# A block-wise epilogue with tokens on partitions behind an attention phase, with centring and projection folded into the router's and the experts' weights

### What is the reference?

```python
t = _to_tokens(x)                                   # x: output of the state-space layer, (8, 1024, 64)
t = t + _L1_attn_ref(_ln_t(t), w_attn, w_proj)      # causal attention, out @ w_proj
t = t + _L1_ffn_ref(_ln_t(t), router_w, router_b, expert_w, expert_b)
def _ln_t(v, eps=1e-05):
    return (v - jnp.mean(v, -1, keepdims=True)) / jnp.sqrt(jnp.var(v, -1, keepdims=True) + eps)
def _L1_ffn_ref(x, router_w, router_b, expert_w, expert_b):
    router_probs = jax.nn.softmax(x @ router_w + router_b, axis=-1)
    top_p, top_i = jax.lax.top_k(router_probs, 2)
    top_p = top_p / jnp.sum(top_p, axis=-1, keepdims=True)
    expert_out = jnp.einsum('bnd,edc->bnec', x, expert_w) + expert_b
    gathered = jnp.take_along_axis(expert_out, top_i[..., None], axis=2)
    return jnp.einsum('bnk,bnkc->bnc', top_p, gathered)
```

### Which lines change?

The tasks of the epilogue are now the same nine for every block, in slots at fixed distances behind its last value product. The tokens are on partitions throughout. The first half of x1 (the residual input) and the transposed attention output lie above each other in one tile, `both` (64 + 64 rows; the second half's x1 rows are written there by GpSimd, the first half's moved by a DMA, `x1_moved`), so that one matmul gives residual plus projection and, through folded weights, the logits before the variance scaling; another gives the experts' outputs. The folded weights are made once, on the chip, ahead of attention. The variance comes from bn_stats on VectorE and a power on GpSimd; the experts' biases are added through a transpose of the kept gates and a small matmul. The last block's expert product has PSUM bank 4 for itself. The output is stored by block, tokens by channels, and the host transposes it (a layout change, no arithmetic).

```diff
-EPILOGUES = ((0, 1, 2, 3), (4, 5), (6, 7))
-GATE_PARTS = 2
-STEPS = {'heads': 1, 'attn_t': 1, 'centre': 1, 'variance': 2, 'router': 1, 'project': 1, 'expert': 1}
+EPILOGUE = (("heads", 0), ("attn_t", 1), ("mix", 2), ("logits", 3), ("rank", 4), ("expert", 5), ("kept_t", 5), ("bias", 6),
+            ("send", 9))
...
+        tasks += [(done[i] + HEADS_LAG + lag, kind, i) for kind, lag in EPILOGUE]
...
SyncE:
+                sp.wait_ge(x1_ready, 1)
+                sp.dma_start(both[C:P, half_of(0)], both[0:C, half_of(1)]).then_inc(x1_moved, 16)
...
+                        elif kind == "send":
+                            sp.wait_ge(combined, n + 1)
+                            sp.dma_start(out[block(i), :], out_sb[:, n % 2, :]).then_inc(stored[n % 2], 16)
...
GpSimd:
+                            pool.wait_ge(row_known, n + 1)
+                            pool.tensor_tensor(row_rstd[:, n % 2, :], row_mv[:, n % 2, 1:2], minus_half[:, :], ALU.pow)\
+                                .then_inc(row_rooted, 1)
...
ScalarE:
-                            act.activation(ln_sq[rows, cols], ps[rows, 7, cols], ACT.Square).then_inc(squared2, 1)
-                            act.copy(cen2[rows, cols], ps[rows, 7, cols]).then_inc(misc_emptied, 1)
...
+                            act.copy(both[0:C, block(arg)], ps[0:C, 7, 0:P]).then_inc(misc_emptied, 1)
+                        elif kind == "mix":
...
+                            act.copy(mixed[:, n % 2, :], ps[:, 7, 0:MIX_W]).then_inc(misc_emptied, 1)
+                        elif kind == "logits":
...
+                            act.activation(gate_e[:, n % 2, 0, :], logits[:, n % 2, :], ACT.Exp, bias=neg_top[:, n % 2, :])\
                                .then_inc(gate_exped, 1)
+                        elif kind == "kept_t":
+                            act.copy(kept_t[:, ORDER.index(arg) % 2, :], ps[0:E, 7, 0:P]).then_inc(misc_emptied, 1)
...
VectorE, once:
+                dve.wait_ge(weights_mixing, 1)
+                dve.tensor_copy(w_centred[:, :], ps[:, 0, :]).then_inc(weights_mixed, 1)
+                dve.tensor_copy(w_mix[:, C:MIX_W], ps[:, 2, 0:E]).then_inc(weights_mixed, 1)
+                dve.tensor_copy(w_mix[:, 0:C], w_late("w_mix")).then_inc(weights_mixed, 1)
+                dve.wait_ge(weights_mixing, 2)
+                dve.tensor_copy(w_centred[0:C, :], ps[0:C, 1, :]).then_inc(weights_mixed, 1)
+                dve.tensor_copy(w_mix[0:C, C:MIX_W], ps[0:C, 3, 0:E]).then_inc(weights_mixed, 1)
VectorE, for each block:
+                def row_statistics(n):
+                    then(dve.bn_stats(row_stats[:, :], mixed[:, n % 2, 0:C]))
+                    then(dve.bn_aggr(row_mv[:, n % 2, :], row_stats[:, :]))
+                    dve.tensor_scalar(row_mv[:, n % 2, 1:2], row_mv[:, n % 2, 1:2], LN_EPS, None, ALU.add)\
+                       .then_inc(row_known, 1)
+                def make_logits(n):
+                    dve.wait_ge(row_rooted, n + 1)
+                    then(dve.scalar_tensor_tensor(logits[:, n % 2, :], mixed[:, n % 2, C:MIX_W], row_rstd[:, n % 2, :],
+                                                  w_late("b_router"), ALU.mult, ALU.add))
+                    dve.tensor_reduce(neg_top[:, n % 2, :], logits[:, n % 2, :], AX.X, ALU.max, negate=True)\
+                       .then_inc(logits_ready, 1)
+                def rank_experts(n):
...
+                    dve.wait_ge(gate_exped, n + 1)
+                    then(dve.tensor_tensor(more, ex.unsqueeze(1).to_broadcast([P, E, E]),
+                                           ex.unsqueeze(2).to_broadcast([P, E, E]), ALU.subtract))
+                    then(dve.tensor_tensor(before, more, w_late("ties").rearrange("p (e f) -> p e f", e=E), ALU.is_gt))
+                    then(dve.tensor_reduce(gate_rank[:, :], before, AX.X, ALU.add))
+                    dve.scalar_tensor_tensor(kept, gate_rank[:, :], 2.0, ex, ALU.is_lt, ALU.mult).then_inc(ranked, 1)
...
+                def mix_experts(n):
...
+                    ins = dve.tensor_tensor(moe[:, n % 2, :, :], experts, kept.unsqueeze(1).to_broadcast([P, C, E]),
+                                            ALU.mult)
...
+                    then(dve.tensor_reduce(moe_sum[:, :], moe[:, n % 2, :, :], AX.X, ALU.add))
+                    then(dve.tensor_reduce(gate_m[:, 0, :], kept, AX.X, ALU.add))
+                    then(dve.reciprocal(gate_m[:, 1, :], gate_m[:, 0, :]))
+                def finish_rows(n):
+                    ins = dve.scalar_tensor_tensor(moe_biased[:, :], moe_sum[:, :], row_rstd[:, n % 2, :], ps[:, 7, 0:C],
+                                                   ALU.mult, ALU.add)
...
+                    dve.scalar_tensor_tensor(out_sb[:, n % 2, :], moe_biased[:, :], gate_m[:, 1, :], mixed[:, n % 2, 0:C],
+                                             ALU.mult, ALU.add).then_inc(combined, 1)
...
TensorE, once (ahead of the attention):
-                for h in range(NH):
-                    last = pe.matmul(ps[0:C, 2, rows_of(h)], w_late("w_proj_t", C), w_late("centre", C)[:, 0:C],
-                                     start=True, stop=True)
-                last.then_inc(proj_ps, 1)
...
-                keep_warm(WARM[4], 0)
+                for h in range(NH):
+                    centre = w_late("centre", C)[:, 0:C]
+                    pe.matmul(ps[rows_of(h), 0, :], centre, w_late("w_expert", C), start=True, stop=True)
+                    last = pe.matmul(ps[rows_of(h), 2, 0:E], centre, w_late("w_router", C), start=True, stop=True)
+                last.then_inc(weights_mixing, 1)
+                keep_warm(10, 4)
+                pe.wait_ge(weights_mixed, 2)
+                pe.matmul(ps[0:C, 1, :], w_late("w_proj_t", C), w_centred[0:C, :], start=True, stop=True)
+                pe.matmul(ps[0:C, 3, 0:E], w_late("w_proj_t", C), w_mix[0:C, C:MIX_W], start=True, stop=True)\
+                  .then_inc(weights_mixing, 1)
+                keep_warm(WARM[4] - 10, 4)
TensorE, for each block (the tasks "centre", "variance", "router", "project", "expert", "out" of a group go):
+                    elif kind == "mix":
...
+                        last = pe.matmul(bank[:, 0:MIX_W], both[:, block(arg)], w_mix[:, :], start=True, stop=True)
+                    elif kind == "expert":
+                        last = pe.matmul(bank, both[:, block(arg)], w_centred[:, :], start=True, stop=True)
+                    elif kind == "kept_t":
+                        n = ORDER.index(arg)
+                        pe.wait_ge(ranked, n + 1)
+                        last = pe.transpose(bank[0:E, 0:P], gate_e[:, n % 2, 1, :], ident)
+                    else:
+                        last = pe.matmul(bank[:, 0:C], kept_t[:, ORDER.index(arg) % 2, :], w_late("b_expert", E),
                                          start=True, stop=True)
...
+                        if task == ("expert", LAST):
+                            pe.wait_ge(maxed, len(MAX_UNITS))
+                            pe.matmul(ps[:, expert_bank(LAST), :], both[:, block(LAST)], w_centred[:, :],
+                                      start=True, stop=True).then_inc(last_experts, 1)
```

More of the change, by code:

```diff
@@ L37 @@
 QUAD = 4
-K1 = C + 32
+MIX_W = C + E
 KQ = 9 * DH
@@ L133 @@
 SLOTS = attention_slots()
-MISC_ORDER = [task for _, _, _, tasks in SLOTS for task in tasks if task[0] != "gates"]
+MISC_ORDER = [task for _, _, _, tasks in SLOTS for task in tasks
+              if task[0] not in ("logits", "rank", "send") and task != ("expert", ORDER[-1])]
 MAXIMA_ORDER = [arg for kind, arg in MISC_ORDER if kind == "maxima"]
-EXPERT_ORDER = [arg for kind, arg in MISC_ORDER if kind == "expert"]
-LAST_GROUP = len(EPILOGUES) - 1
+LAST = ORDER[-1]
 def build_program():
@@ L237, in build_program @@
         attn = sb("attn", [P, 2, C])
[L238 to L243, removed]
+        mixed = sb("mixed", [P, 2, MIX_W])
+        row_stats = sb("row_stats", [P, 6])
+        row_mv = sb("row_mv", [P, 2, 2])
+        row_rstd = sb("row_rstd", [P, 2, 1])
+        logits = sb("logits", [P, 2, E])
+        neg_top = sb("neg_top", [P, 2, 1])
+        gate_e = sb("gate_e", [P, 2, 2, E])
+        gate_m = sb("gate_m", [P, 2, 1])
+        gate_pairs = sb("gate_pairs", [P, 2, E, E])
+        gate_rank = sb("gate_rank", [P, E])
+        kept_t = sb("kept_t", [E, 2, P])
+        moe_sum = sb("moe_sum", [P, C])
+        moe_biased = sb("moe_biased", [P, C])
+        out_sb = sb("out_sb", [P, 2, C])
         def w_early(name, rows=P):
@@ L626, in _ @@
                     for kind, arg in tasks:
-                        if kind in ("maxima", "attn_t", "centre", "variance"):
+                        if kind in ("maxima", "attn_t", "mix", "kept_t"):
                             act.wait_ge(misc_filled, misc_number(kind, arg) + 1)
@@ L632, in _ @@
                         elif kind == "attn_t":
-                            act.copy(attn_t[:, block(arg)], ps[0:C, 7, 0:P]).then_inc(misc_emptied, 1)
-                        elif kind == "centre":
```

(49 more changed lines are left out.)

147 lines of the change are left out of this document (49 added, 98 removed).

### Where does the old version spend its time?

How to read it: one execution, slowest core, us unless ns; L and a number is a source line. 1 busy time by engine, 2 the same in 40 slices (tenths; PEclk the granted TensorE clock), 3 DMA queues, 4 the chain that set the end, 5 groups by cost and what they waited for, 6 DMA issues and landing times.

```text
span 248.7 us, 4559 instructions; the slowest of 8 cores (239.6 to 248.7 us)
## 1 busy us (share of the span) xinstructions
PE 190.7 (77%) x1392; PEld 95.3 (38%) x1392; DVE 144.5 (58%) x246; ACT 107.2 (43%) x173; POOL 81.3 (33%) x105
## 2 busy tenths in 40 slices
PE   4893898679798778960967987997799787795681
PEld 1230333223232223620535655645365355463221
DVE  3039879999999551200685884846478941350043
ACT  2047687958765024400013553555243346653200
POOL 0640889969999522300114311200300110100000
PEclk9996799999999999996597997999569999999555
DMA  4700000000000000548700000000000001000000
GB/s 92 237 21 0 1 1 1 3 0 0 3 0 0 3 0 1 185 108 154 146 3 3 5 4 2 3 2 4 0 4 2 0 3 27 3 0 13 0 1 11
DMA packets 5583, 6.50 MB, mean 26 GB/s; under 512 B 920, under 2 KB 4856, under 8 KB 5560
## 3 DMA queue, kind: packets, MB, share of 16 engines
q1 hardware_dynamic: 5224, 5.77, 9.8%
q10 hardware_dynamic: 336, 0.44, 0.6%
HBM read 4.58 MB, written 1.62 MB: 25 GB/s over the span
## 4 chain that ended last, share of the span: by engine, by line
PE 41%; DVE 17%; issue 15%; ACT 11%; DMA 9%; POOL 3%; DVEq 1%; SPq 1%; ACTq 1%; POOLq 0%
PE ps L1073 7%; PE ps L1109 6%; PE ps L1091 6%; DVE state L748 5%; ACT state L610 4%; DMA k_stack<-qk_dram 3%; DVE part_max L814 3%; DMA spare<-biases_in 2%; DVE ps L733 2%; PE ps L1164 2%; PE ps L924 2%; POOL read L446 2%; PE ps L1077 1%; PE ps L1143 1%; PE ps L934 1%
## 5 line engine op out<-in xcount | busy, mean ns | idle before, releaser
L814 DVE TENSOR_REDUCE part_max<-ps 128x4 f32<-128x512 f32 x72 | 47.8, 687 | 30.5 <-PE ps L1077 24.6
L610 ACT ACTIVATE state<-ps 128x1024 f32<-128x1024 f32 x36 | 36.6, 1023 | 31.2 <-PE ps L1091 31.0
L1073 PE MATMUL ps<-k_stack,state 128*128 128x512 bf16 (+3 forms) x104 | 33.1, 355 | 15.3 <-DMA k_stack<-qk_dram 8.5
L446 POOL TENSOR_TENSOR read<-state,c_sb 128x512 f32<-128x512 f32 x28 | 35.6, 1285 | 13.8 <-DVE state L748 13.8
L987 PE MATMUL ps<-read,early 128*128 128x512 f32 x64 | 32.8, 596 | 1.0 <-POOL read L446 0.4
L496 POOL TENSOR_SCALAR_AFFINE_SELECT state<-state 128x1024 f32<-128x1024 f32 x8 | 8.7, 1092 | 66.0 <-ACT state L610 66.0
L1091 PE MATMUL ps<-state,k_stack 128*128 128x128 bf16 x288 | 24.4, 234 | 1.1 <-ACT state L610 0.6
L1109 PE MATMUL ps<-state,v_aug 128*32 128x128 f32 x576 | 22.6, 285 | 3.0 <-ACT state L610 1.9
L1091 PEld LDWEIGHTS ps<-state,k_stack 128*128 128x128 bf16 x288 | 20.1, 106 | 8.2 <-issue 6.6
L1073 PEld LDWEIGHTS ps<-k_stack,state 128*128 128x128 bf16 x104 | 11.3, 109 | 28.5 <-issue 27.2
L969 PE MATMUL ps<-bc_parts,pick 128*128 128x512 bf16 x32 | 12.8, 401 | 11.4 <-DVE state L748 9.3
(11 more groups left out here) (166 smaller groups left out, 263.5 us busy)
## 6 DMA issues: line engine op xcount, KB each, us to landing
state<-qk_dram SPq DMA_DIRECT2D x6, 192.0 KB
k_stack<-qk_dram SPq DMA_DIRECT2D x6, 192.0 KB
qk_dram<-parts_home SPq DMA_DIRECT2D x4, 256.0 KB, 2.3
late<-late_in SPq DMA_DIRECT2D x1, 837.0 KB, 4.7
early<-early_in SPq DMA_DIRECT2D x1, 272.0 KB, 4.1
xs<-xs_in ACTq DMA_DIRECT2D x1, 256.0 KB, 4.2
x_halves<-x_halves_in SPq DMA_DIRECT2D x1, 256.0 KB, 5.0
qk_dram<-bc_rest SPq DMA_DIRECT2D x2, 128.0 KB, 2.3
```

The costliest lines, as they stand in the source:

```text
L446: pool.tensor_tensor(read[:, k % READS, :], state[:, k, :], c_sb[:, k % COPIES, :], ALU.mult)\
L610: act.activation(probs[:, e % PROBS].rearrange("p h q -> p (h q)"), scores, ACT.Exp, scale=SCALE)\
L814: dve.tensor_reduce(part_max[:, first[0], first[1]:first[1] + 4], ps[:, 4 + n % 2, :].rearrange("p (b k) -> p b k", b=4), AX.X, ALU.max)\
L1073: last = pe.matmul(bank[:, at * P:(at + run) * P], q_stack[:, h, block(i)], k_stack[:, h, j * P:(j + run) * P], start=True, stop=not diagonal)
```

### How fast was the old version?

| what | value |
|---|---|
| median of 3 runs | 249.65 us (249.34 to 251.71) |
| profiled execution | 250.24 us |
| span of the slowest core (core 1) | 248.7 us |
| spans of the cores | 239.6 to 248.7 us |
| busy: TensorE, VectorE, ScalarE, GpSimd | 77%, 58%, 43%, 33% |
| chain that ended last: TensorE, VectorE, issue, ScalarE, DMA | 41%, 17%, 15%, 11%, 9% |

### What happened to the run time?

Slower: a run takes 7.5% more time than it did.

The changed kernel takes 269.08 us (median of four runs, 266.07 to 271.21), the kernel before 250.25 us (249.34 to 251.71): ratio 1.0755, 95% interval 1.0665 to 1.0846. It is slower by 18.8 us. The profiled execution took 268.97 us, with a span of 267.4 us on the slowest core (core 7).

The account below looks back on a forecast made before the run. The prediction took a chain of dependent steps, not a busy engine, to bound the kernel where the change acts. 249.65 - 9.4 (tail) + 1.5 (loss ahead of it) = 241.8 us, 8 times in 10 between 237.5 and 247.5.

Parts of the forecast that it names:

- The tail: Behind block 7's transposed attention output at 229.64 us: 7.3 us of dependent steps instead of 16.7, giving back 9.4 us.
- The stretch ahead of the tail: Up to 227 us, TensorE 76 to 81% busy: waits show only in part, 1.5 us net loss.
- VectorE's additional work: Ahead of the tail: about 15 us more of small steps and gaps, mostly where VectorE is 57% busy.
- The order inside the slots: In each block TensorE and ScalarE wait for VectorE; at bank 7 TensorE stands about 1 us, some 7 in all.
- TensorE's saving: Ahead of the tail: products lost, some 10 us in blocks 0 to 5, four small ones gained; about 4 us less.
- a falling clock: Late slots: clock drops with gaps, adds 2 us; with in-order waits ends at 252 us; slower by over 1%: 0.05.

### Why was the prediction wrong?

The change forecast at 241.8 us took 269.08, slower by 18.8 us where 8 us of gain were expected. Point by point:

**The tail: right, a little too large.** The prediction priced what is left behind the attention output of block 7 by its dependent steps: 7.3 us instead of 16.7, a gain of 9.4. Measured: 8.36 us instead of 16.72, a gain of 8.4. The steps were the right ones. The mixing product and its copy took 1.5 us where 1.0 was put, the power on GpSimd and the exponential on ScalarE with their handovers 1.3 where 0.9 was put.

**The stretch ahead of the tail: this step failed.** It was put at 1.5 us of net loss and lost 27.5 us, net all of it while the row maxima run: they start at 119.6 us (119.3 before) and end 27.8 us later. From 132 us to the last row maximum TensorE was without work for 26.6 us instead of 9.0, and busy 10.2 us longer at a granted clock of 0.79 instead of 0.88. Three parts of the term were wrong.

*VectorE's additional work was taken as hidden, because VectorE was 57% busy.* That is the main error. The 57% is a mean over 190 to 210 us of the kernel before, a stretch that mixes two stages: up to 200.7 us, where the last row maximum has been reduced, VectorE was busy for 10.05 of 10.7 us, behind it for 1.3 of 9.3. Over the row maxima from 132 us on it was busy for 70% (47.90 of 68.70 us), and TensorE for 87%. And the idle time that is left there isn't simply free. The row maxima tie two engines together: TensorE fills two PSUM banks, and may fill the next only when VectorE has reduced one. Part of the idle time of an engine in such an exchange is the time in which it waits for the other, and work put ahead of the next reduction delays the reduction and then TensorE. The kernel before, given 63 small steps (19.6 us busy) that nobody waits for, took 265.89 instead of 249.75 us; TensorE's waits for the row maxima rose from 6.1 to 15.9 us, and up to the last of them 12.6 us were lost at a clock no lower than before (0.92 against 0.88). The amount was put too low as well: the forecast had about 15 us of steps and gaps, and VectorE was busy 14.3 us longer up to the last value product, with 69 instructions more; with about 0.1 us between two steps that is an estimate of 21 us.

*The order inside the slots was seen in one place only.* The prediction named the transpose of the kept gates (10.3 us of waits for the emptying of bank 7, some 7 forecast) and missed a second one as dear: GpSimd's new power stands ahead of its splitting of the row maxima in the same slot, and waits for TensorE's product, ScalarE's copy and three VectorE steps; TensorE stood up to 3.6 us at the maxima's transpose, 9.4 us behind GpSimd and 3.3 behind VectorE in all. These waits add up to about what TensorE was without work for in addition, but taking them away gave back only about half: with the maxima first in their slot the kernel took 261.21 us, with the gates' transpose one slot later as well 258.62, and TensorE's wait for the reductions of the row maxima rose from 4.2 us (6.1 in the kernel before) to 8.6. TensorE met the late VectorE at its next task. A list of waits isn't a list of savings.

*TensorE's saving was there, and the clock took more than it.* About 4 us less busy time were forecast. Behind the row maxima, at a clock of 1.00 in both kernels, TensorE was busy 3.0 us less; with the chain of small steps left out in seven blocks, at a clock of 0.93 (0.91 in the kernel before), it was busy for 77.2 instead of 81.5 us from 132 us to the last value product. In the changed kernel it was busy 7.2 us more, with as many matmuls, at a clock of 0.83. The prediction named a falling clock as a risk of 2 us, in a course of things that ended at 252 us.

**The main cause, stated outright.** Per block the change puts a chain of small VectorE steps, with answers from ScalarE and GpSimd in between, into the slots where VectorE and TensorE exchange row maxima. Without this chain in seven of the eight blocks, and with the two moves in the order of tasks, the kernel took 242.82 us. Taken apart by the ratios to the kernel before, each measured beside its own runs of it (1.0755, 1.0341, 1.0127, 0.9749), the order in the slots cost 10.3 us, the answers in the chain 5.3 us (all steps kept, but on constants), and the 77 steps themselves 9.4 us; by the medians it is 10.5, 8.6 and 7.2 us. The intervals are 2 to 3 us to either side, so the sum of the last two, about 15 us, is shown, and its division isn't. One profiled execution of each kernel agrees: from the first row maximum to the last it is 108.2 us in the changed kernel, 99.9 with the two moves, 94.5 without the answers, 86.3 without the chain, and 80.7 in the kernel before. The terms aren't independent: moving the gates' transpose alone gave 4.0 us by the ratios where 8 were expected, and taking only 35 of the steps away gave 1.6 us (3.7 by the medians), which the intervals don't separate from none.

That the kernel without the chain comes within 1.0 us of the forecast is in part luck. It leaves out the ranking of the experts in seven blocks, which the kernel before does in groups; its row maxima still take 5.6 us longer than in the kernel before, and the stretch behind them 4.7 us less.

**The clock.** It isn't needed for the loss: 12.6 us were lost by extra steps at a clock no lower. It takes its share in the changed kernel, and it can take more: with the epilogues of seven blocks put off behind the maxima, the time from the first maximum to the last was 25.8 us less than with the two moves alone, but the rest ran at 0.59 and the kernel took 266.02 us. Why the clock falls stays open, and more idle time doesn't explain it by itself: up to the last row maximum TensorE was without work for 22.1 us with the extra steps in the kernel before, at 0.92, and for 22.6 us in the changed kernel with the two moves, at 0.82. What the put-off order would take at full clock wasn't tried and stays open too.

**Small steps have a fixed price.** In the trace of the changed kernel, the means of one in ns:

```profile
L812 DVE TENSOR_REDUCE part_max<-ps 128x4 f32<-128x512 f32 x66 | 43.9, 687 | 20.8 <-PE ps L1081 10.7 <-PE ps L1085 8.2 <-DVE gate_e L863 0.7
...
L876 DVE TENSOR_REDUCE moe_sum<-state 128x64 f32<-128x512 f32 x8 | 5.5, 685 | 0.8
...
L877 DVE TENSOR_REDUCE gate_m<-gate_e 128x1 f32<-128x8 f32 x8 | 1.3, 161 | 0.8
```

A reduction of 8 columns out of SBUF takes 161 ns and one of 512 columns 685 ns: 64 times the columns for 4.3 times the time, and about 0.1 us stand between one dependent step and the next. By block instead of by group, the gates' steps are paid eight times instead of three. The Trainium skill says in "VectorE: DVE Perf Modes", section "The TRN2 errata — SBUF-src ops pay a fixed extra latency per instruction", that SBUF latency shows between instructions and not within a tile: "many small tiles pay it per-tile". The trace agrees that a fixed part is paid per instruction. That it is the latency of SBUF it doesn't show: the same 512 columns out of PSUM (`ps`) took 687 ns.

### What carries over to other kernels?

Before work is put into the idle time of an engine, see whom it is idle for: where two engines hand buffers to each other, much of each one's idle time is the other's work, and a step put there can cost nearly its full time (16 us for 63 steps of 19.6 us that nobody waited for). And read the busy share in the stage where the work will stand: half of the row that gave 57% lay behind it. In a static list of slots an engine that waits for an answer holds back everything behind it in its program; so put the tasks whose inputs are long ready first in their slot (one line, 8 us), and look at every engine's order, not at TensorE's alone. A finer division that shortens the tail (by 8.4 us here) multiplies the small steps: price them by count, at 0.16 us and up, plus the gap, whatever their size.

### What did the runs show of the hardware?

The granted clock can stay near the lower of its two levels (1.2 of 2.4 GHz) over a long stretch with about as many matmuls as another has at full clock: 0.59 over 55.6 us with TensorE busy for 41.33 us, against 1.00 over 26 us with 21.80 us. The mean duration of the same 128x128 bf16 score product rose from 220 to 290 ns there. What makes the difference isn't shown. GpSimd's power of a 128x1 column took 0.55 us, where its 128x8 subtraction took 0.20.
